# Idle fills as steps of their own, silu and two rsqrt on ScalarE, and ScalarE evicting the transposed expert activations

**Trace summary.** How to read it: one execution, slowest core, us unless ns; L and a number is a source line. 1 busy time by engine, 2 the same in 40 slices (tenths; PEclk the granted TensorE clock), 3 DMA queues, 4 the chain that set the end, 5 groups by cost and what they waited for, 6 DMA issues and landing times.

```text
span 158.6 us, 6599 instructions
## 1 busy us (share of the span) xinstructions
PE 148.7 (94%) x2660; PEld 113.5 (72%) x2660; DVE 94.0 (59%) x284; ACT 89.5 (56%) x189; POOL 73.1 (46%) x119
## 2 busy tenths in 40 slices
PE   7997398999999999999999999999999999999992
PEld 7586184666679778789665848864867877899992
DVE  5736698726639867563107485664847975774311
ACT  0490000442365958798972244639787989576640
POOL 5589899941606318070001024132523494898500
PEclk9998555555558999999999999999999999999999
DMA  3999237767998778877606776500000000001021
GB/s 41 304 343 393 77 73 250 223 195 228 296 320 236 237 221 236 232 230 235 205 11 197 244 224 223 177 4 0 4 4 4 4 6 4 0 4 39 0 66 33
DMA packets 14814, 23.10 MB, mean 146 GB/s; under 512 B 2670, under 2 KB 5167, under 8 KB 14784
## 3 DMA queue, kind: packets, MB, share of 16 engines
q1 hardware_dynamic: 13842, 22.40, 45.2%
q10 hardware_dynamic: 942, 0.28, 0.8%
HBM read 22.10 MB, written 0.52 MB: 143 GB/s over the span
## 4 chain that ended last, share of the span: by engine, by line
PE 82%; POOL 7%; DVE 3%; issue 3%; DMA 2%; ACTq 1%; ACT 0%; DVEq 0%; POOLq 0%
PE ps L423 12%; PE ps L578 9%; PE ps L567 9%; PE ps L525 8%; PE ps L440 7%; PE ps L612 5%; PE ps L590 5%; PE ps L622 4%; PE ps L547 4%; PE ps L507 3%; PE ps L562 3%; PE ps L493 3%; PE ps L502 2%; DMA idx<-in_idx 2%; PE ps L474 1%
## 5 line engine op out<-in xcount | busy, mean ns | idle before, releaser
L1007 POOL TENSOR_TENSOR sc<-sc,mx 128x512 f32<-128x512 f32 x16 | 16.8, 1051 | 28.1 <-DVE mx L895 28.1
L1024 POOL TENSOR_SCALAR vare<-mv 128x2 f32<-128x2 f32 x24 | 5.7, 236 | 40.0 <-DVE mv L842 39.8
L1025 POOL TENSOR_TENSOR rstd<-vare,minus_half 128x2 f32<-128x2 f32 x24 | 17.2, 717 | 2.0
L687 ACT ACTIVATE kex<-ps,hm 128x256 f32<-128x256 f32 x32 | 12.5, 475 | 9.4 <-PE ps L493 9.4
L440 PE MATMUL ps<-idle_bf 128*128 128x128 bf16 x182 | 16.2, 241 | 1.3 <-DVE res L834 1.3
L440 PEld LDWEIGHTS ps<-idle_bf 128*128 128x128 bf16 x182 | 13.2, 110 | 3.8 <-DVE res L834 2.2
L578 PE MATMUL ps<-tab,hg 128*128 128x128 f32 x128 | 15.6, 276 | 0.0
L578 PEld LDWEIGHTS ps<-tab,hg 128*128 128x128 f32 x128 | 14.9, 192 | 0.5
L567 PE MATMUL ps<-xt,tab 128*128 128x256 f32 x64 | 15.1, 382 | 0.0
L738 ACT ACTIVATE hg<-ps,tab 128x256 f32<-128x256 f32 x32 | 12.7, 476 | 3.3 <-PE ps L567 3.2
L525 PE MATMUL ps<-kex,qv 32*32 32x128 f32 x512 | 13.2, 309 | 1.2 <-issue 0.6
(11 more groups left out here) (140 smaller groups left out, 312.4 us busy)
## 6 DMA issues: line engine op xcount, KB each, us to landing
wexp_i<-in_wexp SPq DMA_DIRECT2D x32, 256.0 KB, 3.2
wexp_o<-in_wexp SPq DMA_DIRECT2D x32, 256.0 KB, 3.1
fm<-in_fside SPq DMA_DIRECT2D x2, 512.0 KB, 6.9
hg<-in_fside SPq DMA_DIRECT2D x2, 512.0 KB, 10.9
tab<-in_tab SPq DMA_DIRECT2D x1, 768.0 KB, 5.8
tab<-in_tab SPq DMA_DIRECT2D x1, 576.0 KB, 9.8
xt<-in_xt SPq DMA_DIRECT2D x1, 512.0 KB, 4.5
x_in<-in_x SPq DMA_DIRECT2D x1, 512.0 KB, 6.1
```

The costliest lines, as they stand in the source:

```text
L687: ins = act.activation(kex[:, k, :, h, :], one("k" + layer, u)[:, 0:TOK].rearrange("p (i s) -> p i s", i=NS), ACT.Copy, scale=hm8[:, h:h + 1])
L1007: ins = pool.tensor_tensor(some, some, mx[:, u, half * n:(half + 1) * n, None].broadcast_to([P, n, S]), ALU.subtract)
L1025: ins = pool.tensor_tensor(rstd[:, tl], vare[:, tl], minus_half[:], ALU.pow)
```

**Timings so far.**

| what | value |
|---|---|
| time, median of 3 runs | 159.5 us (157.9 to 161.59) |
| the profiled execution's own time | 160.39 us |
| span of the profiled execution | 158.6 us |
| mean granted TensorE clock | 0.891 |
| busy: TensorE, weight load | 148.7 us (94%), 113.5 us |
| busy: VectorE, ScalarE, GpSimd | 94.0 us, 89.5 us, 73.1 us |
| chain that ended last, by engine | PE 82%, POOL 7%, DVE 3%, issue 3% |
| idle matmuls (L440) in the chain | 7.5% of the span |
| mean of one 128x512 eviction from PSUM | VectorE 682 ns (`evet`, x8), ScalarE 595 ns (`evpt`, x16) |

**Reference program.**

```python
hidden = gelu(x @ down_W.T + down_b)                     # 128 -> 32
hidden = einsum('bsa,boa->bso', hidden, expert_W[idx]) + expert_b[idx] + domain_emb[idx]
x = layernorm(hidden @ up_W.T + up_b + x)                # norm a
# block 1
emb = silu(concat(sin(e), cos(e))) @ W_ada + b_ada       # e from the timestep
x = ln(x) * (1 + scale) + shift                          # norm b, scale and shift are halves of emb
p = softmax(where(mask, -inf, q @ k.T / sqrt(8) + bias)) # 16 heads of 8
x = x + (p @ v) @ Wo + bo;  x = x + gelu2(ln(x)*g2+beta2 @ W1 + b1) @ W2 + b2
# block 2: h = gelu(x @ Wi[e] + bi[e]); x = layernorm(h @ Wo[e] + bo[e] + x) * gamma[e] + beta[e]
# block 3: causal attention + MLP; out = x_in + gate * (x3 - x_in)
```

**Modification.**

- Idle matmuls become steps of their own, `fill.u@b+n`, with a bank that is free at that point of the list: 320 in 33 steps, where 182 stood ahead of steps before. The opening run grows from 36 to 42.
- silu is one ScalarE activation; the table set for sine and silu is loaded at the start of ScalarE's stream.
- rstd_a and rstd_b run on ScalarE as Ln and Exp; the other rstd steps stay on GpSimd. The table switch stands behind the wait for the statistics.
- `evet` runs on ScalarE.
- The gate's load is issued by the sync engine. The whole list is laid out anew; the part to the middle of attention's first unit is shown.

```diff
-WARM_UP = 36
+WARM_UP = 42
...
-w_oh0 w_ang w_silu w_selc w_embc ebias res0 stat_a pre_a aff_a stat_b pre_b aff_b mx1 cn1 res1 stat_c norm_c
-res2 evet res3 stat_e pre_e aff_e stat_f norm_f mx3 cn3 res4 stat_g norm_g fin
+w_oh0 w_ang w_selc w_embc ebias res0 stat_a pre_a aff_a stat_b pre_b aff_b mx1 cn1 res1 stat_c norm_c res2 res3
+stat_e pre_e aff_e stat_f norm_f mx3 cn3 res4 stat_g norm_g fin
 """.split(),
     "act": """
-w_sin w_exp gelu0 ev_b kex1 evqv1 vbd1 exp1 evpt1 evct1 ev_c act1 ev_d gelu2 ev_f kex3 evqv3 vbd3 exp3 evpt3
-evct3 ev_g act3
+w_sin w_silu gelu0 rstd_a rstd_b ev_b kex1 evqv1 vbd1 exp1 evpt1 evct1 ev_c act1 ev_d gelu2 evet ev_f kex3 evqv3
+vbd3 exp3 evpt3 evct3 ev_g act3
 """.split(),
     "pool": """
-w_oh2 w_ohx w_hm w_pre w_neg w_seq w_tb fmm rstd_a rstd_b sub1 rstd_c rstd_e rstd_f sub3 rstd_g dx qx
+w_oh2 w_ohx w_hm w_pre w_neg w_seq w_tb fmm sub1 rstd_c rstd_e rstd_f sub3 rstd_g dx qx
...
-w_hm.0 w_oh0.0 w_sel.0 w_ang.0 w_oh2.0 w_ohx.0 down.0@4 w_selc.0 down.1@0 gelu0.0 down.2@1 down.3@2 w_tb.0 gelu0.1
-expert.0@3+14 gelu0.2 expert.1@6 gelu0.3 ebias.0 expert.2@5 w_pre.0 w_sin.0 w_bc.0 ebias.1 up.0@4 expert.3@6 res0.0
-w_seq.0 w_exp.0 stat_a.0 up.1@4 w_be.0 pre_a.0 rstd_a.0 w_silu.0 w_neg.0 aff_a.0 w_emb.0 fmm.0 res0.1 stat_a.1
-w_embc.0 wi.0 pre_a.1 ada.0@4+21 rstd_a.1 stat_b.0 aff_a.1 rstd_b.0 ada.1@7 pre_b.0 fmm.1 aff_b.0 stat_b.1 tr_b.0@4
-ev_b.0 pre_b.1 k1.0@4 ebias.2 rstd_b.1 ebias.3 up.2@5 kex1.0 qv1.0@6 fmm.2 aff_b.1 res0.2 stat_a.2 pre_a.2 tr_b.1@7
-evqv1.0 ada.2@0 fmm.3 ev_b.1 wo.0 vbd1.0 sa1.0@2 up.3@1 sc1.0 res0.3 k1.1@5 mx1.0 rstd_a.2 ada.3@4 kex1.1 qv1.1@1
-sub1.0 aff_a.2 evqv1.1 sa1.1@6+9 exp1.0 sc1.1 stat_b.2 vbd1.1 pt1.0@2 mx1.1 rstd_b.2 evpt1.0 sub1.1 ctx1.0@5+13
...
+w_hm.0 w_oh0.0 w_sel.0 w_oh2.0 w_ang.0 w_ohx.0 down.0@4 w_sin.0 w_selc.0 down.1@0 w_silu.0 down.2@1 gelu0.0 down.3@2
+fill.0@3+2 w_emb.0 gelu0.1 fill.1@3+2 expert.0@3 w_embc.0 gelu0.2 expert.1@6 gelu0.3 ebias.0 expert.2@7 ebias.1
+w_tb.0 up.0@5 expert.3@4 res0.0 up.1@6 stat_a.0 w_seq.0 w_bc.0 pre_a.0 rstd_a.0 w_neg.0 fill.2@0+20 ada.0@5 res0.1
+stat_a.1 w_pre.0 ada.1@6 wi.0 aff_a.0 rstd_a.1 fmm.0 stat_b.0 pre_b.0 rstd_b.0 aff_b.0 pre_a.1 fill.3@0+65 tr_b.0@5
+fmm.1 aff_a.1 ev_b.0 fill.4@0+13 k1.0@5 fill.5@0+5 qv1.0@0 kex1.0 fmm.2 stat_b.1 pre_b.1 evqv1.0 rstd_b.1
+fill.6@1+15 sa1.0@2 ebias.2 wo.0 vbd1.0 aff_b.1 up.2@1 fmm.3 sc1.0 ebias.3 tr_b.1@5 up.3@4 mx1.0 ev_b.1 fill.7@7+7
+k1.1@0 sub1.0 fill.8@7+5 qv1.1@5 kex1.1 res0.2 res0.3 fill.9@7+2 ada.2@1 evqv1.1 stat_a.2 vbd1.1 sa1.1@6 pre_a.2
+ada.3@0 stat_a.3 rstd_a.2 sc1.1 exp1.0 aff_a.2 stat_b.2 fill.10@2+10 pt1.0@2 rstd_a.3 mx1.1 rstd_b.2 wi.1 evpt1.0
...
+        if name == "fill":
+            listed.append((name, "pe", u))
+            zeros[u] = int(n)
+            bank_of[name, u] = int(bank)
+            readers, t = owner.get(int(bank), ([], 0))
+            previous[name, u] = [(r, t) for r in readers]
+            continue
         listed.append((name, ENGINE[name], u))
-        zeros[name, u] = int(n or 0)
...
+                if name == "fill":
+                    reuse(pe, name, u)
+                    for _ in range(ZEROS[u]):
+                        pe.matmul(ps[:, BANK_OF[name, u], 0:P], idle_bf[:], idle_bf[:], start=True, stop=True)
+                    continue
...
-                for _ in range(ZEROS[name, u]):
-                    pe.matmul(o[:, 0:P], idle_bf[:], idle_bf[:], start=True, stop=True)
...
+            act.preload_act_table_set("silu_and_others")
...
-            table = ["none"]
+            table = ["silu"]
...
-                elif name == "w_exp":
+                elif name == "w_silu":
                     act.wait_ge(done["w_sin"], 1)
-                    if table[0] != "ln":
-                        act.preload_act_table_set("natural_log_exp_and_others")
-                        table[0] = "ln"
-                    ins = act.activation(ang[:, 2, :], ang[:, 1, :], ACT.Exp, scale=-1.0)
+                    ins = act.activation(silu_t[:], ang[:, 1, :], ACT.Silu)
...
+                elif name in ("rstd_a", "rstd_b"):
+
+                    act.wait_ge(done["stat_" + layer], u + 1)
+                    if table[0] != "ln":
+                        act.preload_act_table_set("natural_log_exp_and_others")
+                        table[0] = "ln"
+                    if name == "rstd_a" and u == 0:
+                        act.wait_ge(preset, PRESETS)
+                    link(act.activation(vare[:, tl], mv[:, tl, 1], ACT.Ln, bias=eps[:]))
+                    ins = act.activation(rstd[:, tl], vare[:, tl], ACT.Exp, scale=-0.5)
...
+                elif name == "evet":
+                    for j in range(J):
+                        act.wait_ge(done["et"], piece("et", u, j))
+                        ins = act.activation(hg[:, k, :, j, :],
+                                             two("et", u)[:, j * 512:(j + 1) * 512].rearrange("p (c q) -> p c q", c=C),
+                                             ACT.Copy)
+                        if j < J - 1:
+                            ins.then_inc(done[name], 1)
...
-                elif name == "w_silu":
-
-                    dve.wait_ge(done["w_exp"], 1)
-                    link(dve.tensor_scalar(ang[:, 3, :], ang[:, 2, :], 1.0, None, ALU.add))
-                    link(dve.reciprocal(ang[:, 2, :], ang[:, 3, :]))
-                    ins = dve.tensor_tensor(silu_t[:], ang[:, 1, :], ang[:, 2, :], ALU.mult)
...
-                elif name == "evet":
-                    for j in range(J):
-                        dve.wait_ge(done["et"], piece("et", u, j))
-                        ins = dve.tensor_copy(hg[:, k, :, j, :],
-                                              two("et", u)[:, j * 512:(j + 1) * 512].rearrange("p (c q) -> p c q", c=C))
-                        if j < J - 1:
-                            ins.then_inc(done[name], 1)
```

More of the change, by code:

```diff
@@ L133 @@
 SAME_BANK = {"sc1": ("sa1",), "sc3": ("sa3",)}
-PRESETS = 3
+PRESETS = 4
 LAID_OUT = """
-w_hm.0 w_oh0.0 w_sel.0 w_ang.0 w_oh2.0 w_ohx.0 down.0@4 w_selc.0 down.1@0 gelu0.0 down.2@1 down.3@2 w_tb.0 gelu0.1
-expert.0@3+14 gelu0.2 expert.1@6 gelu0.3 ebias.0 expert.2@5 w_pre.0 w_sin.0 w_bc.0 ebias.1 up.0@4 expert.3@6 res0.0
-w_seq.0 w_exp.0 stat_a.0 up.1@4 w_be.0 pre_a.0 rstd_a.0 w_silu.0 w_neg.0 aff_a.0 w_emb.0 fmm.0 res0.1 stat_a.1
-w_embc.0 wi.0 pre_a.1 ada.0@4+21 rstd_a.1 stat_b.0 aff_a.1 rstd_b.0 ada.1@7 pre_b.0 fmm.1 aff_b.0 stat_b.1 tr_b.0@4
@@ L143 @@
-ev_b.0 pre_b.1 k1.0@4 ebias.2 rstd_b.1 ebias.3 up.2@5 kex1.0 qv1.0@6 fmm.2 aff_b.1 res0.2 stat_a.2 pre_a.2 tr_b.1@7
-evqv1.0 ada.2@0 fmm.3 ev_b.1 wo.0 vbd1.0 sa1.0@2 up.3@1 sc1.0 res0.3 k1.1@5 mx1.0 rstd_a.2 ada.3@4 kex1.1 qv1.1@1
-sub1.0 aff_a.2 evqv1.1 sa1.1@6+9 exp1.0 sc1.1 stat_b.2 vbd1.1 pt1.0@2 mx1.1 rstd_b.2 evpt1.0 sub1.1 ctx1.0@5+13
-w_t3.0 wi.1 pre_b.2 aff_b.2 exp1.1 stat_a.3 tr_b.2@1+17 pt1.1@2 ev_b.2 pre_a.3 rstd_a.3 evpt1.1 k1.2@6 cn1.0
-qv1.2@7+4 aff_a.3 kex1.2 stat_b.3 ct1.0@5 ctx1.1@0 pre_b.3 rstd_b.3 evqv1.2 sa1.2@2+2 vbd1.2 aff_b.3 cn1.1 sc1.2
@@ new lines @@
+k1.1@0 sub1.0 fill.8@7+5 qv1.1@5 kex1.1 res0.2 res0.3 fill.9@7+2 ada.2@1 evqv1.1 stat_a.2 vbd1.1 sa1.1@6 pre_a.2
+ada.3@0 stat_a.3 rstd_a.2 sc1.1 exp1.0 aff_a.2 stat_b.2 fill.10@2+10 pt1.0@2 rstd_a.3 mx1.1 rstd_b.2 wi.1 evpt1.0
+sub1.1 fill.11@4+22 ctx1.0@4 cn1.0 exp1.1 pre_b.2 fill.12@5+20 ct1.0@5 fill.13@2+5 pt1.1@2 aff_b.2 evct1.0 pre_a.3
+evpt1.1 tr_b.2@4 wo1.0@1 aff_a.3 ctx1.1@5 stat_b.3 ev_b.2 k1.2@4 rstd_b.3 cn1.1 fill.14@6+5 qv1.2@6 kex1.2 pre_b.3
+aff_b.3 ct1.1@7 res1.0 tr_b.3@5 evqv1.2 stat_c.0 wo.1 evct1.1 fill.15@2+8 sa1.2@2 ev_b.3 wo1.1@4 rstd_c.0 vbd1.2
@@ new lines @@
+k1.3@7 norm_c.0 sc1.2 kex1.3 qv1.3@5 mx1.2 tr_c.0@6 evqv1.3 sub1.2 ev_c.0 fill.16@0+10 sa1.3@0 vbd1.3 ff1.0@6 res1.1
+stat_c.1 exp1.2 rstd_c.1 sc1.3 pt1.2@2 act1.0 norm_c.1 mx1.3 tr_c.1@4 wi.2 fill.17@5+10 fo1.0@5 sub1.3 evpt1.2
+fill.18@6+2 ctx1.2@6 res2.0 ev_c.1 tr_d.0@7 exp1.3 ff1.1@0 cn1.2 ct1.2@6 pt1.3@2 evct1.2 act1.1 wo1.2@6 res1.2
+stat_c.2 fill.19@5+14 fo1.1@6 rstd_c.2 w_be.0 ev_d.0 norm_c.2 evpt1.3 fill.20@5+3 tr_c.2@7 res2.1 ctx1.3@5 ev_c.2
+tr_d.1@4 ff1.2@0 cn1.3 ev_d.1 act1.2 wo.2 ct1.3@6 fo1.2@7 evct1.3 wo1.3@6 res2.2 fill.21@2+3 tr_d.2@7 res1.3 e1.0@2
@@ new lines @@
+stat_c.3 ev_d.2 rstd_c.3 norm_c.3 gelu2.0 e1.1@4 gelu2.1 tr_c.3@0 wi.3 et.0@6 evet.0 et.1@2 e2.0@1 evet.1 ev_c.3
+e2.1@0 res3.0 stat_e.0 rstd_e.0 gb.0@1 ff1.3@4 res3.1 pre_e.0 aff_e.0 act1.3 gb.1@0 stat_f.0 e1.2@6 wo.3 stat_e.1
+rstd_f.0 pre_e.1 rstd_e.1 norm_f.0 gelu2.2 fo1.3@1 aff_e.1 stat_f.1 rstd_f.1 tr_f.0@0 et.2@2 res2.3 ev_f.0 norm_f.1
+tr_d.3@1 evet.2 k3.0@0 e2.2@4 ev_d.3 kex3.0 qv3.0@5 res3.2 w_t3.0 stat_e.2 gb.2@4 tr_f.1@6 evqv3.0 rstd_e.2 e1.3@2
+pre_e.2 vbd3.0 aff_e.2 stat_f.2 ev_f.1 gelu2.3 rstd_f.2 sa3.0@0 k3.1@7 sc3.0 norm_f.2 kex3.1 et.3@4 mx3.0 tr_f.2@6
@@ new lines @@
+qv3.1@2 evet.3 sub3.0 fill.22@3+3 e2.3@3 evqv3.1 vbd3.1 ev_f.2 sa3.1@4 exp3.0 res3.3 k3.2@2 stat_e.3 gb.3@3 sc3.1
```

(28 more changed lines are left out.)

**Effect.** The edit cost 5.6% of the run time.

The changed kernel took 168.87 us (median of 10 runs, 166.3 to 174.02), the kernel before, run beside it, 161.12 us (10 runs, 157.9 to 163.02). The medians differ by 7.7 us, and the fastest run of the changed kernel (166.3) is above the slowest of the kernel before (163.02). Some executions of a kernel come out a per cent or more slower at a lower granted clock, so every ratio here is of the faster executions of both kernels alone, while the medians are of all. The ratio is 1.0555, with a 95% interval of 1.0395 to 1.0715: slower. The profiled execution of the changed kernel took 168.24 us, with a span of 166.3 us.

The account below looks back on a forecast made before the run. The prediction took TensorE to set the end, at half speed for a third of the time. It summed 159.5 - 4 (earlier attention start) - 7 (clock) + 1 (idle matmuls) = 149.5 us, range 143 to 157.

Parts of the forecast that it names:

- the work behind 48 us hardly changes: After 48 us: almost no change; expert eviction on ScalarE worth at most 1 us, new fills costing about as much.
- The other side: Clock falls at 15 us, stays low till 48, extra idle matmuls on the path: about 163 us; slower by over 2%, 0.10.
- The start of attention 4 us sooner: Attention's first transpose, at 25.7 us before, comes some 4 us sooner, estimated from TensorE's idle time of 1.31 and 2.26 us.
- their price: The 85 idle matmuls filling the gap: 5.8 us at full clock, 9.8 us at half clock (115 ns each).
- The clock: Between 26 and 48 us: 22 us of TensorE work shrink to 11, VectorE becomes the limit, 6 to 8 us gained.
- TensorE had little to do: Near 15 us: the clock fell where TensorE was busy 2.69, then 1.74 us of four, waiting for silu and first rstd.
- a third: Share of the time TensorE ran at half speed, the clock falling near 15 us and returning near 48 us.
- 1 us for the idle matmuls: The +1 in the sum; the new fills behind 48 us cost about as much as the eviction's at most 1 us.
- The eviction: Expert eviction moved to ScalarE at nearly the same cost, giving VectorE room: worth at most 1 us.

**Why the prediction was wrong.**

The forecast was 149.5 us, faster by some 10 us, with a range of 143 to 157 us; the kernel took 168.87 us against 161.12 us.

**The main cause of the slowdown is a load that the new order puts late.** The change lays the whole list anew, and among the many moved words it takes the 768 KB load of the last block's weights from ahead of the second unit's expert weights to behind the last unit's. The sync engine works in order, so it issued the load at 100.74 us in place of 39.2 us, and TensorE, which needs these weights for the last block's first key projection, stood still for 9.15 us from 97.86 us on. With that one word put back in the changed kernel it took 158.66 us, 10.2 us less, and its ratio to the kernel before was 0.989 (0.9806 to 0.9974). With that one word moved in the kernel before, and nothing else, it took 167.11 us in a single run, 5.9 us over that kernel's 161.22 us, with a stall of 5.1 us. The Trainium skill, page "DMA: Bandwidth & Descriptors", section "Anatomy of one DMA — SWDGE (gpsimd) path", says that DMA engines "do not wait on semaphores" and that any wait happens on the issuing sequencer before dispatch; the trace agrees in so far as the wait stands on the sync engine: it waited 3.2 us there for the buffer of the expert loads that began at 81.68 us, and the load, which needs no buffer, was issued 0.05 us behind the last of them (92.15 + 8.54 = 100.69 us).

**The failed step.** The prediction said that "the work behind 48 us hardly changes". It costed the operations whose code the diff touches, and took the new list as a reordering of the same work. The list is also the sync engine's program, and the position of one load in it, a term that the sum held at nothing, was worth 10.2 us, against 2.5 us for all the rest of the change together (158.66 against 161.12 us). That load stands in no sentence of the prediction. It was not the only step that failed: with the load at its old place the kernel was still outside the predicted range, and it came into the range, at 154.83 us, only when the 65 idle matmuls ahead of attention's first transpose were cut to 8 as well.

**The other side was named for the wrong reason.** The prediction gave 0.10 to a slower time, by a clock that stays low till 48 us with the extra idle matmuls on the path, and about 163 us. That did not happen: the clock was back at 25 us.

**The start of attention 4 us sooner: right in the data, lost at TensorE.** The prediction let attention's first transpose start some 4 us sooner, since silu and the first two rstd leave the queue behind GpSimd's setup. Its data was ready at 20.95 us against 25.61 us, 4.66 us sooner. That this much came is in part luck: in two traces of the changed kernel with the load put back it was ready at 22.61 and 22.55 us, 3.0 us sooner than before, since the embedding's matmuls began 1.3 us later there and a step of VectorE ran beside GpSimd's mask additions and took 2.7 us in place of 0.6 us. How much of the gain is silu's or rstd's and how much the new order's, no run tells. And the transpose itself did not start sooner but 1 us later, at 26.74 us against 25.71 us, because 65 idle matmuls ran in front of it. The prediction had their price, 115 ns each at half clock, and still counted the early start in full. Cut to 8, together with the load at its old place, the kernel took 154.83 us, 3.8 us less than with 65.

**The clock.** The prediction counted 6 to 8 us from the clock "if it holds, or comes back soon after". It argued that the clock fell because TensorE had little to do, and the traces speak against that. In the kernel before, TensorE worked until 14.69 us and the clock fell at about 14.8 us (0.91 from 14 to 15 us): the gap came with the fall and not ahead of it. In the changed kernel TensorE was busy for 4.00 of 4.00 us from 12 us on, against 2.69 before, and the clock fell at about 14.9 us, ahead even of the 20 idle matmuls that start at 15.27 us. So filling the gap could not hold it. It did come back sooner, at 25.2 us against 49 us, and did so also with only 8 idle matmuls in place of 65; what brought it back sooner than before no run isolates. The Trainium skill, page "TensorE: Matmul & The Clock Gate", Part 1, says that "the default state is throttled, and activity releases the throttle"; the fall in the 9.15 us stall agrees, the one at 15 us under unbroken work it doesn't explain.

From attention's first transpose, where the changed kernel was 1.0 us behind, to the last block's first key projection, where it was 3.3 us ahead, it won some 4.3 us. That is what the clock, the new order and the extra idle matmuls gave together, where the prediction had 7 us for the clock. Between 26.74 and 49 us idle matmuls took 8.1 us of TensorE's time, against 2.4 us between 25.71 and 49 us before, a candidate for the rest that no run isolates. Part of them only fill waits: TensorE was busy for 3.90 us of the four from 40 to 44 us with the short fill, and for 2.41 us when the late idle matmuls were gone as well. Of the lead of 3.3 us, 2.5 us were there at the end with the load at its old place.

**Two slips in the prediction's numbers.** Half clock from 14.8 to 49 us is about a fifth of the 158.6 us, not a third. And the sum adds 1 us for the idle matmuls but leaves out the 1 us that the eviction was to bring; with both it is 148.5 us. Neither changes the outcome.

**The eviction.** The prediction gave the move of the expert eviction to ScalarE "at most 1 us", and nothing in the runs speaks against it: with it back on VectorE, and the load at its old place, the kernel took 159.59 us against 158.66 us, with nearly the same interval of the ratio (0.9847 to 0.9972 and 0.9806 to 0.9974).

**What to carry to other kernels.**

When a schedule is laid out anew, follow every load that some step waits for once: its new place in its queue, what stands in front of it, when that is free, and when the first reader comes. Here a load that needs no buffer did best ahead of those that wait for one. And an idle matmul ahead of a step is free only until that step's data is there: here the data was ready at 21 us and the step started at 27 us.

**What the runs showed of the hardware.**

The granted clock fell between 12 and 15 us in every trace, from about 12.5 us (the changed kernel with the load put back) to 14.9 us, with TensorE busy for 4.00 of the 4.00 us from 8 to 12 us in all of them but one (3.11 in the kernel with 8 idle matmuls in place of 65). The kernel before with the load late also ran at half clock from about 7.1 to 10.6 us. So the busy share did not tell in these runs whether the clock would hold.

VectorE's SCALAR_TENSOR_TENSOR with both tensor inputs in SBUF took up to 1350 ns while GpSimd's additions of two tensors ran without a break, and about 345 ns otherwise; with one input in PSUM it kept its time. In the traces with the load put back, two of them ahead of attention's first transpose took 2.65 and 2.68 us together. For the changed kernel (least, median and most ns):

```profile
L886 DVE SCALAR_TENSOR_TENSOR nrm<-res,mv,ps x16: 336/342/349, 19.7 to 124.6; 128x128 f32<-128x128 f32 x16
L886 DVE SCALAR_TENSOR_TENSOR nrm<-res,mv,rows x8: 345/350/1348, 14.9 to 45.4; 128x128 f32<-128x128 f32 x8
```

The Trainium skill, page "SBUF — State Buffer", section "SBUF: two separate sides", says that VectorE with two SBUF inputs and GpSimd share one pair of ports, which one of them holds for a whole instruction, when the GpSimd instruction reads SBUF. The rows agree: the 1003 ns that 1348 has over 345 fit into a wait for the rest of one GpSimd addition (1263 ns in the mask step), and beside GpSimd's MEMSET, which reads nothing (15.35 to 17.37 us), two of these operations took 0.61 us together in the changed kernel's trace, as they do alone.
